# Squaring rounds 3 to 8 of the matrix exponentials: from the two routing stages into the last two units of layer 0's attention

### Which function is being tuned?

```python
gens = normal(NROT=3, 128, 128) * 0.02
rot = expm(gens[0])
for i in range(1, NROT):
    rot = rot @ expm(gens[i])
nonabel = moe @ rot
```

### What does the change do?

Rounds 0 to 2 stay in the first routing stage; the second has no rounds left. Rounds 3, 4 and 5 go behind steps 7, 9 and 11 of the last but one unit of layer 0's attention, rounds 6, 7 and 8 behind steps 2, 4 and 6 of the last unit. Each takes two of the three banks that the row maxima use in turn, and VectorE, not ScalarE, copies the results back. The count of PSUM uses of the last unit is adapted. In the routing stages the counting matmuls and the exponential are written after a fixed number of early rounds, so that they are there without any round too.

```diff
--- before.py
+++ after.py
@@ -556,6 +556,24 @@
                     if t > 0:
                         take_gates(t - 1)
 
+        def square(pe, k, j, into):
+
+            a, b = 1 - j, j
+            if k < SQUARINGS:
+                for i in range(NROT):
+                    dst = into[:, i * D:(i + 1) * D]
+                    pe.matmul(dst, two_ident[:], E[:, b, i, :], start=True, stop=False)
+                    if k == SQUARINGS - 1:
+                        pe.matmul(dst, ident[:], ident[:], start=False, stop=False)
+                    m = pe.matmul(dst, E[:, a, i, :], E[:, b, i, :], start=False, stop=True)
+                return m
+            i = k - SQUARINGS + 1
+            if j == 0:
+                return pe.matmul(into[:, 0:D], E[:, 1, 0, :], E[:, 0, i, :], start=True, stop=True)
+            return pe.matmul(into[:, 0:D], E[:, 0, i, :], E[:, 1, 0, :], start=True, stop=True)
+
+        FIRST_LATE = 3
+
         def squarings(first, end):
 
 
@@ -565,18 +583,8 @@
             def multiply(pe, k, e_ready, e_out):
                 if k > first:
                     pe.wait_ge(e_out, k - first)
-                if k < SQUARINGS:
-                    for out, a, b in ((pairs[0], 1, 0), (pairs[1], 0, 1)):
-                        for i in range(NROT):
-                            dst = out[:, i * D:(i + 1) * D]
-                            pe.matmul(dst, two_ident[:], E[:, b, i, :], start=True, stop=False)
-                            if k == SQUARINGS - 1:
-                                pe.matmul(dst, ident[:], ident[:], start=False, stop=False)
-                            m = pe.matmul(dst, E[:, a, i, :], E[:, b, i, :], start=False, stop=True)
-                else:
-                    i = k - SQUARINGS + 1
-                    pe.matmul(pairs[0][:, 0:D], E[:, 1, 0, :], E[:, 0, i, :], start=True, stop=True)
-                    m = pe.matmul(pairs[1][:, 0:D], E[:, 0, i, :], E[:, 1, 0, :], start=True, stop=True)
+                for j in range(2):
+                    m = square(pe, k, j, pairs[j])
                 m.then_inc(e_ready, 1)
 
             def take(act, k, e_ready, e_out):
@@ -629,22 +637,24 @@
 
                 @block.scalar
                 def _(act):
-                    for k in rounds:
-                        if k - rounds[0] == early:
-                            act.wait_ge(gap_ready, 1)
-                            act.activation(rank[:], rank[:], ACT.Exp).then_inc(exp_ready, 1)
+                    for n in range(early):
+                        take(act, rounds[n], e_ready, e_out)
+                    act.wait_ge(gap_ready, 1)
+                    act.activation(rank[:], rank[:], ACT.Exp).then_inc(exp_ready, 1)
+                    for k in rounds[early:]:
                         take(act, k, e_ready, e_out)
 
                 @block.tensor
                 def _(pe):
-                    for k in rounds:
-                        if k - rounds[0] == early:
-                            pe.wait_ge(member_ready, 1)
-                            rows = member[:].rearrange("p n e -> p (n e)")
-
-                            pe.matmul(ps[:, 0, 0:CELLS], before[:], rows, start=True, stop=True)
-                            pe.matmul(ps[:, 0, CELLS:2 * CELLS], ones[:], rows, start=True, stop=True)\
-                                .then_inc(counted, 1)
+                    for n in range(early):
+                        multiply(pe, rounds[n], e_ready, e_out)
+                    pe.wait_ge(member_ready, 1)
+                    rows = member[:].rearrange("p n e -> p (n e)")
+
+                    pe.matmul(ps[:, 0, 0:CELLS], before[:], rows, start=True, stop=True)
+                    pe.matmul(ps[:, 0, CELLS:2 * CELLS], ones[:], rows, start=True, stop=True)\
+                        .then_inc(counted, 1)
+                    for k in rounds[early:]:
                         multiply(pe, k, e_ready, e_out)
 
                 @block.vector
@@ -840,7 +850,7 @@
                 for g in range(GROUPS):
                     take_values(pool, 0, g)
 
-            route(0, 1, *squarings(0, 4), sync=begin_loads, gpsimd=begin_values,
+            route(0, 1, *squarings(0, FIRST_LATE), sync=begin_loads, gpsimd=begin_values,
                   spare=ATT[:].rearrange("p n d -> p (n d)"))
 
             o_sb = sb("o_sb", [P, TILE], F32, c)
@@ -859,6 +869,7 @@
                     "pv_done", "o_out", "o_turned", "shift_ready", "shift_turned", "shift_out",
                     "shift_in", "dve_steps_b"))
             scattered, named = sem("scattered", c), sem("named", c)
+            squared = sem("squared", c)
             block = c.enter_context(nc.Block(no_gpsimd_drain=True))
 
 
@@ -874,6 +885,12 @@
             CHUNKS = chunks_of(0) + chunks_of(1)
             NC = len(CHUNKS)
             HALFC = NC // 2
+
+
+
+            ROUNDS_AT = {(GROUPS - 2, 7): 3, (GROUPS - 2, 9): 4, (GROUPS - 2, 11): 5,
+                         (GROUPS - 1, 2): 6, (GROUPS - 1, 4): 7, (GROUPS - 1, 6): 8}
+            assert FIRST_LATE == 3 and SQUARINGS + NROT - 1 == 9
             PARTS = 5
 
             STEPS = [(qt, kb) for qt in range(2) for kb in range(4 * (qt + 1))]
@@ -919,7 +936,8 @@
 
 
             ends = {g: {"has_next": g + 1 < GROUPS, "has_after": g + 2 < GROUPS,
-                        "missing": HALFC * (g + 1 == GROUPS)} for g in range(1, GROUPS)}
+                        "missing": (HALFC - 2 * sum(at[0] == g - 1 for at in ROUNDS_AT)) * (g + 1 == GROUPS)}
+                    for g in range(1, GROUPS)}
 
             def before_unit(b, g):
                 return (b, g - 1) if g else (b - 1, GROUPS - 1)
@@ -1018,6 +1036,18 @@
                     pe.transpose(ps[0:3 * GH * BLK, bank, :].bitcast(BF16)[:, 0:P],
                                  shift[:].rearrange("x p c q -> x (p c q)"), identb[:]).then_inc(shift_turned, 1)
 
+                def squaring(uses, k):
+
+                    if k > FIRST_LATE:
+                        pe.wait_ge(bank_free, last_squared[0] + len(BANKS) + 1)
+                    for j in range(2):
+                        n, bank = uses.take()
+                        pe.wait_ge(bank_free, n + 1)
+                        square(pe, k, j, ps[:, bank, 0:NROT * D]).then_inc(squared, 1)
+                    last_squared[0] = n
+
+                last_squared = [0]
+
                 def turn_output(uses, b, g, qt):
                     n, bank = uses.take()
                     pe.wait_ge(o_out, b * (2 * GROUPS) + 2 * g + qt + 2)
@@ -1100,6 +1130,8 @@
                             turn_output(uses, b, g, 0)
                         if s == SHIFT_STEP and has_next:
                             turn_shift(uses, *after(b, g, 1))
+                        if b == BATCH - 1 and (g, s) in ROUNDS_AT:
+                            squaring(uses, ROUNDS_AT[g, s])
                     return uses
 
                 pe.sem_inc(pv_done, 2)
@@ -1167,6 +1199,21 @@
                                                      ALU.add, ALU.max, accum_out=dst).then_inc(bank_free, 1)
                         else:
                             dve.tensor_reduce(dst, ps[:, bank, 0:w], AX.X, ALU.max).then_inc(bank_free, 1)
+
+                def take_squares(uses, k):
+
+                    banks = [uses.take()[1] for j in range(2)]
+                    dve.wait_ge(squared, 2 * (k - FIRST_LATE + 1))
+                    for j, bank in enumerate(banks):
+                        if k < SQUARINGS:
+                            m = dve.tensor_copy(E[:, j], ps[:, bank, 0:NROT * D].rearrange("p (g d) -> p g d", g=NROT))
+                        elif k < SQUARINGS + NROT - 2:
+                            m = dve.tensor_copy(E[:, j, 0, :], ps[:, bank, 0:D])
+                        elif j == 0:
+                            m = dve.tensor_copy(rot[:], ps[:, bank, 0:D])
+                        else:
+                            m = dve.tensor_copy(E[:, 1, 0, :], ps[:, bank, 0:D])
+                        m.then_inc(bank_free, 1)
 
                 def take_output(uses, cnt, b, g, qt):
                     bank = uses.take()[1]
@@ -1224,6 +1271,8 @@
                                 make_shift(uses, cnt, *after(b, g, 1))
                         if s == SHIFT_STEP and has_next:
                             take_shift(uses, *after(b, g, 1))
+                        if b == BATCH - 1 and (g, s) in ROUNDS_AT:
+                            take_squares(uses, ROUNDS_AT[g, s])
                     assert cnt.n == (DVE_STEPS if has_next else 2)
                     return uses, cnt
 
@@ -1840,7 +1889,7 @@
                 load_queries(sp, b)
             load_u2(sp)
 
-        route(1, 2, *squarings(4, SQUARINGS + NROT - 1), sync=load_early)
+        route(1, 0, range(0), None, None, sync=load_early)
 
 
 
```

### What does the profiler show before the change?

How to read it: one execution, slowest core, us unless ns; L and a number is a source line. 1 busy time by engine, 2 the same in 40 slices (tenths; PEclk the granted TensorE clock), 3 DMA queues, 4 the chain that set the end, 5 groups by cost and what they waited for, 6 DMA issues and landing times. The chain is left out here.

```text
span 1131.6 us, 25794 instructions
## 1 busy us (share of the span) xinstructions
PE 997.1 (88%) x8789; PEld 668.2 (59%) x8789; DVE 785.4 (69%) x2367; ACT 708.4 (63%) x1262; POOL 332.2 (29%) x458
## 2 busy tenths in 40 slices
PE   5968999999999999999869999976889978999974
PEld 3761333333333333333349999964667768999953
DVE  5759898888888888889138888848664433333346
ACT  4630466666666666666758888837835548777553
POOL 2031277600000000000003555540027642666620
PEclk9985799999999999999889999997989998999988
DMA  5531632331113111300426666323053384444252
GB/s 142 141 103 56 213 95 90 87 103 43 38 37 100 46 37 37 97 16 2 135 59 195 201 199 201 119 77 90 1 141 101 102 115 139 154 147 158 77 149 77
DMA packets 130390, 116.46 MB, mean 103 GB/s; under 512 B 26643, under 2 KB 115068, under 8 KB 130266
## 3 DMA queue, kind: packets, MB, share of 16 engines
q1 hardware_dynamic: 117466, 85.11, 28.3%
q0 software_dynamic: 11680, 29.36, 7.7%
q10 hardware_dynamic: 1120, 0.40, 0.2%
HBM read 74.35 MB, written 39.55 MB: 101 GB/s over the span
## 5 line engine op out<-in xcount | busy, mean ns | idle before, releaser
L1139 ACT ACTIVATE probs<-ps 128x1024 f32<-128x1024 f32 (+3 forms) x384 | 290.8, 812 | 188.1 <-PE ps L1048 132.0
L1166 DVE CUSTOM_DVE_ANT_0 masked<-ps,strip_q 128x384 bf16<-128x384 f32 (+3 forms) x512 | 233.1, 485 | 24.4 <-PE ps L1011 19.9
L1011 PE MATMUL ps<-ks,qs 48*128 48x512 bf16 (+3 forms) x768 | 228.1, 346 | 17.3 <-DVE maxima L1166 6.1
L1271 POOL DMA_INDIRECT y_rows<-y,places x156 | 156.9, 1006 | 136.1 <-DVE y L1303 91.6
L1169 DVE TENSOR_REDUCE maxima<-ps 128x1 f32<-128x512 f32 x256 | 176.3, 689 | 22.8 <-PE ps L1011 19.9
L1064 PE MATMUL ps<-probs,vs 128*32 128x256 f32 (+3 forms) x2048 | 177.9, 423 | 0.3 <-ACT o_sb L1129 0.3
L1011 PEld LDWEIGHTS ps<-ks,qs 48*128 48x128 bf16 x768 | 63.7, 94 | 185.9 <-DVE maxima L1166 49.9
L1038 PE MATMUL ps<-qs,ks 51*128 51x512 bf16 (+3 forms) x768 | 153.0, 333 | 9.3 <-ACT probs L1139 7.4
L718 POOL DMA_INDIRECT x_slots<-XN,slot_of x128 | 125.1, 977 | 59.2 <-issue 37.7
L828 POOL COPY vs<-V 128x256 f32<-128x256 f32 x16 | 6.3, 405 | 240.8 <-PE ps L1064 240.8
L2124 ACT ACTIVATE hid<-ps,vec 128x256 f32<-128x256 f32 x156 | 59.3, 495 | 28.0 <-PE ps L1255 28.0
(11 more groups left out here) (263 smaller groups left out, 1762.1 us busy)
## 6 DMA issues: line engine op xcount, KB each, us to landing
x_slots<-blank POOLq DMA_DIRECT2D x6, 1872.0 KB, 13.0
w<-in_L_ffn_w_dram SPq DMA_DIRECT2D x86, 128.0 KB, 3.5
wg<-in_L_ffn_wg_dram SPq DMA_DIRECT2D x39, 256.0 KB
picked<-in_L_ffn_w_dram SPq DMA_DIRECT2D x39, 256.0 KB
picked<-y_rows SPq DMA_DIRECT2D x32, 256.0 KB, 5.2
xs<-x_slots SPq DMA_DIRECT2D x19, 288.0 KB, 3.0
picked<-x_slots SPq DMA_DIRECT2D x19, 288.0 KB
qk_parts<-probs SPq DMA_DIRECT2D x36, 128.0 KB, 2.4
```

The lines of the kernel that those rows point to most:

```text
L1011: pe.matmul(ps[:, bank, 0:w], qs[g][rows, a, qb * P:(qb + 1) * P], ks[g][rows, a, kt * TILE:kt * TILE + w], start=True, stop=True).then_in ...
L1139: act.activation(probs[:, s % 2, 2 * pair:2 * pair + 2, 0:w], ps[:, 2 + 2 * (k % 2):4 + 2 * (k % 2), 0:w], ACT.Exp)\
L1166: dve.tensor_tensor_reduce(masked[:, BANKS.index(bank), 0:w], ps[:, bank, 0:w], strip_q[:, TILE - w:], 1.0, NEG, ALU.add, ALU.max, accum_o ...
L1271: pool.indirect_dma_start(y_rows[layer], bass.IndirectOffsetOnAxis(ap=places[:, s % PLACES, j:j + 1], axis=0), y[:, s % 2, j, :], None, bo ...
```

### How long did it take before?

| | us |
|---|---|
| median of 3 runs | 1138.99 (1133.98 to 1153.12) |
| profiled execution, own time | 1133.3 |
| profiled span | 1131.6 |
| TensorE matmul busy | 997.1 (88%) |
| VectorE busy | 785.4 (69%) |
| ScalarE busy | 708.4 (63%) |
| GpSimd busy | 332.2 (29%) |

### What did the forecast say?

It took TensorE and ScalarE, nearly full in the last attention units, as the limit. 11.3 - 3.9 - 0.8 = 6.6 us longer on the 1138.99 us median, less a little, gave 1144 us, between 1136 and 1153.

### Did it help?

Change in run time: +0.71%.

The changed kernel took 1147.0 us (median of 17 runs), the kernel before 1138.2 (17 runs): ratio 1.0071, 95% interval 1.0046 to 1.0095. Of 1138.2 us that is 8.1 us more, between 5.2 and 10.8. The ratio is taken over the fast executions alone (three of the 17 after were slow, at a lower granted clock), and the profiled execution after (span 1160.1 us) is one of the slow ones, so its span is not used. Stages are compared by their own start and end, the last units of the attention where the clock is 1.00 in both.

A forecast was written before the change was run, and what follows sets the result against it.

The forecast's parts named there:

- The attention grows by 11.3 us: Layer 0's last attention units: 12.9 us of added TensorE matmuls, 1.6 of 3.8 us idle filled, so 11.3 us longer.
- ScalarE is held up and cannot catch up: Last attention units: a 2.7 us block between two scores outlasts ScalarE's work in hand; ScalarE, nearly full, cannot catch up.
- VectorE's copies cost nothing: Last attention units: VectorE is nearly idle there, so its copies of the moved rounds' results cost nothing.
- The first routing stage gives back 3.9 us: First routing stage: it closes only after round 3; taking that out starts layer 0's attention about 3.9 us earlier.
- The second routing stage gives back 0.8 us: Second routing stage: 0.35 us from the last copy plus half of 0.86 us from earlier counting matmuls, about 0.8 together.
- this half: Second routing stage: counting matmuls could start 0.86 us earlier; only half counted, as TensorE will be cold after idling.
- a price of 4.7 us for the squarings in the attention: Strongest opposing case: squarings overlap the attention's exponentials much better, cost under 4.7 us, ending at about 1136 us.

### Why was the prediction right, with one step wrong?

**Main cause.** The change is 8.1 us slower (5.2 to 10.8) because it puts 14.1 us of fp32 matmuls on TensorE, the engine with the least time left in the last two attention units (busy 25.80 of 30.96 us): there the stretch from VectorE's copy of the last unit's shift to its last copied output grew from 30.96 to 43.40 us, at a granted clock of 1.00 in both. The routing stages that lost these matmuls returned only 3.3 us in sum, as most of what they lost ran beside VectorE's longer chain. With 24 of the 58 added pairs of matmuls left out and everything else kept, the stretch fell to 38.03 us, as much as TensorE's busy time fell (5.4 us each). With one round alone moved it was 33.37. Over the six kernels (before, after and four variants) the stretch less TensorE's busy time stays between 2.6 and 5.2 us.

**The attention grows by 11.3 us: right, a little low.** It grew by 12.4. The forecast summed 12.9 us of matmuls, at 0.22 us a pair at the full clock, and expected 1.6 us of idle time to be filled. The rounds held TensorE for 14.1 us, because each costs about 0.2 us more where the stream of matmuls changes over and back: round 4 took 2.87 us for twelve pairs, whose first and last steps are 0.32 and 0.31 us instead of 0.22. Of the 14.1 us, 1.7 did not lengthen the stretch; TensorE's recorded idle time in it fell by 1.1 us, from 5.16 to 4.09. The pair's price agrees with the Trainium skill, page "FP8 and Floating Point Precision", section "TensorE Precision Notes", which gives four passes through the array for true fp32: with 128 columns at 2.4 GHz that is an estimate of 0.21 us, against 0.22 in the trace.

**ScalarE is held up and cannot catch up: right in its result, but a long block is not what it takes.** ScalarE's waits for TensorE rose from 4.2 to 17.2 us in the stretch. The forecast argued with a block of 2.7 us that outlasts what ScalarE has in hand. With rounds 3 to 6 cut into pieces, most of 0.65 us, between scores and values, ScalarE still waited 18.4 us and the stretch was not shorter but longer, 45.74 us. What counts in the main is TensorE's total time: the cuts added 3.84 us to it and won back 1.5 us of its idle time. Whether shorter blocks would pay if a cut cost nothing was not tested.

**VectorE's copies cost nothing: borne out.** They cost it 5 us of busy time in a stretch in which it had been busy 1.9 of 31, and none of TensorE's waits there is put down to one of these copies. Removing matmuls with the copies kept shortened the stretch by all of the matmul time.

**The first routing stage gives back 3.9 us: right.** From its first reduction to the attention's first matmul it went from 19.64 to 15.88 us, 3.8 less. Only the last of its four rounds, round 3, stuck out behind VectorE's chain: it was copied out at 83.35 us, 3.91 after round 2.

**The second routing stage gives back 0.8 us: wrong in sign.** It became 0.43 us longer. The forecast added 0.35 us for the copy that ended behind VectorE's chain and 0.43 for counting matmuls that start 0.86 us earlier, half of which it gave up to a cold TensorE. The term that failed is this half. After 7.48 us without work TensorE stood at a granted clock of 0.50, 1.2 GHz, and the two counting products took 2.11 us to VectorE's scan instead of 1.07: 1.04 us more, where the earlier start brought 0.80. This agrees with the Trainium skill, page "TensorE: Matmul & The Clock Gate", Part 1, which has the idle array at 1.2 GHz as its default. The rounds, which looked like ballast, had kept the clock at 1.00 for the critical matmuls. In all four kernels without rounds in this stage the products ran at 0.50, after 7.1 to 7.5 us without work; with rounds 4 to 8 put back there and round 3 still moved, they took 1.07 us again at a clock of 1.00. From VectorE's scan of the counts to the next stage, where the forecast had its 0.35 us, 0.15 came back.

The cold clock alone cancels the gain but does not make the loss. The rest is a wait on VectorE just before it makes the input of the counting products: 0.50 us instead of 0.15, 0.35 more. It stands in three of the four kernels whose second routing stage has no rounds (17.00 to 17.01 us from first reduction to next stage); in the fourth, with rounds 3 to 8 left out altogether, the wait is 0.15 and the stage 16.65 us, 0.08 longer than the 16.57 before. Where this wait comes from stays open.

**The sum.** Forecast 11.3 - 3.9 - 0.8 = 6.6 us; by stages 12.4 - 3.8 + 0.4 = 9.1; timed 8.1 (5.2 to 10.8). Both misses, 1.1 us in the attention and 1.2 in the second routing stage, made the forecast too low, so it does not owe its number to errors that cancel; but its range, 1136 to 1153 us, would also have held no change at all. Two of its small steps do not follow. It took the 1145.6 us of its sum down to 1144 because the median lay above the profiled time, without a size for this; in the later runs the kernel before came to 1138.2 us and the changed one to 1147.0. And a price of 4.7 us for the squarings in the attention would only have balanced the 4.7 us it hoped to get back, at 1139 us; to end at 1136 they would have had to cost some 3 us less. What the timing left open: with rounds 3 to 8 left out altogether the kernel came to 0.9998 of the time before (0.9958 to 1.0037), so the pure worth of the relief, 3.3 us by stages, is not confirmed by the whole time. With round 3 alone moved the ratio was 0.9986 (0.9948 to 1.0024), which neither proves nor excludes the 1.4 us of gain that its two stages show.

### What carries over to other kernels?

Before work is moved out of a stage, ask how much of it lies behind the stage's longest chain: here it was one round in the first stage, which came back, and 0.35 us in the second, where not even that was kept. Before it is moved into another stage, take the busy share of that stage for the engine that does the work: with TensorE at 83% of the stretch and ScalarE waiting for it, 14.1 us of new work cost 12.4. And work that looks like filling may keep TensorE's clock up for a short critical matmul behind it: two products took 1.07 us behind such work and 2.11 us behind 7.48 us without any.

### What was not expected of the hardware?

TensorE's clock falls in the middle of work too. In the kernel before it was granted 1.00 from 517 to 534 us with TensorE busy 16.31 of 17.00 us, and then fell although the engine stayed as busy (columns as above):

```profile
517.00:534.00 17.00, 16.31 (x208) 7.36 (x202) 14.91 (x52) 11.21 (x18) 0.00 (x0) 1.00 0.01 3
...
534.00:538.00 4.00, 3.74 (x28) 0.93 (x28) 3.31 (x11) 3.57 (x5) 0.00 (x0) 0.81 0.00 0
538.00:542.00 4.00, 3.68 (x22) 1.34 (x23) 3.12 (x13) 1.06 (x2) 0.00 (x0) 0.50 0.02 4
542.00:546.00 4.00, 3.71 (x45) 1.30 (x37) 0.23 (x2) 3.21 (x4) 0.00 (x0) 0.83 0.00 0
```

From one unit's shift copy to the next (517.00 to 545.00) this took 28.00 us; in the kernel with only round 3 moved, whose clock stayed at 1.00 there, the same unit took 26.01 (517.24 to 543.25). Between these two executions the fall was worth 2.0 us. The executions differ in where and how long it falls: in the profiled one of the changed kernel it stayed at 1.00 in the last units and was 0.50 from 160 to 176 us, from 284 to 292 and from 488 to 504.
